# Audio tower on eight cores: convolution in groups of four, and a new order of work up to the first attention rounds

### Which function is being tuned?

```python
# x: 32 sequences x 500 x 64
win = jnp.concatenate([x[:, i:i + 496, :] for i in range(5)], axis=-1)
y = relu(jnp.einsum('btk,ok->bto', win, W) + b)                  # 128 channels
mean = jnp.mean(y, axis=(0, 1)); var = jnp.mean((y - mean) ** 2, axis=(0, 1))
h = (y - mean) * rsqrt(var + 1e-5) * gamma + beta                # over all 32 sequences
# attention on layernorm(h): 8 heads of 16 dims
q, k, v = (gelu(ln @ Ww.T + bw) for Ww, bw in ((Wq, bq), (Wk, bk), (Wv, bv)))
o = softmax(q @ k.T / 4) @ v
h = h + gelu(o @ Wo.T + bo)
# a switching LSTM of four modules over layernorm(h), 496 steps one after another
logits = concat(h_t, c_t, x_t) @ W_sel.T + b_sel; s = argmax(logits)
g = x_t @ W_ih[s].T + h_t @ W_hh[s].T + b_ih[s] + b_hh[s]
h = h + outputs
```

### Which lines change?

The convolution runs in seven groups of four sequences and two last groups of two, over eight PSUM banks, and TensorE no longer waits for the bias vector ahead of it. The inverse root of the first normalisation is an addition on VectorE and a power on GpSimd (power holds -0.5), as the second one has it already, so the square root and its reciprocal are gone there, and the table of Gelu is loaded at the start of the stage. The rests of k move from GpSimd to VectorE. The score groups of the first two rounds stand between and behind the projections. The splits of the fourth sequence stand in the first rounds of the loop. Fewer filling matmuls (keep_clock) stand in the normalisation, and four stand among the scores. The diff, cut to its core:

```diff
-            cps = [ps(f"conv{i}", on=p) for i in range(4)]
-            fill0 = ps("fill0", on=p)
+            BANKS = 8
+            cps = [ps(f"conv{i}", on=p) for i in range(BANKS)]
             END_FILL = 24
-            s_tok, s_par, s_eps = sem("conv_weights_loaded"), sem("params_loaded"), sem("eps_set")
+            s_tokw, s_tok, s_par, s_eps = (sem(n) for n in ("conv_weights_loaded", "conv_params_loaded", "params_loaded", "eps_set"))
             s_x = [sem(f"x_loaded{i}") for i in range(PIECES)]
             s_x0 = [sem(f"x_loaded_first{i}") for i in range(2)]
...
-                    at = n * T_IN
-                    if n >= 2:
-
-                        pe.wait_ge(s_x[n // 2], 32)
-                    if n >= 4:
-
-                        pe.wait_ge(s_relu, n - 2)
-                    for i in range(2):
-                        if n == 0:
+                pe.wait_ge(s_tokw, 16)
+
+                for n, group in [(n, 4) for n in range(0, B_ALL - 4, 4)] + [(B_ALL - 4, 2), (B_ALL - 2, 2)]:
+                    for i in range(n, n + group):
+                        at = i * T_IN
+                        if i < 2:
                             pe.wait_ge(s_x0[i], 32)
+                        elif i % 2 == 0:
+                            pe.wait_ge(s_x[i // 2], 32)
+                        if i >= BANKS:
+
+                            pe.wait_ge(s_relu, i - BANKS + 1)
                         for tap in range(2):
-                            nc.tensor.matmul(cps[(n + i) % 4][:, 0:T], tokw[:, tap, :], X[:, at + i * T_IN + 2 * tap:at + i * T_IN + 2 * tap + T],
-                                             start=tap == 0, stop=False)
-
-                    for i in range(2):
-                        rows = slice(i * D, (i + 1) * D)
-                        nc.tensor.matmul(cps[(n + i) % 4][:, 0:T], tokw[rows, 2, :], X[rows, at + i * T_IN + 4 - i:at + i * T_IN + 4 - i + T],
+                            nc.tensor.matmul(cps[i % BANKS][:, 0:T], tokw[:, tap, :], X[:, at + 2 * tap:at + 2 * tap + T], start=tap == 0, stop=False)
+
+                    for i in range(n, n + group):
+                        at, up = i * T_IN, i % 2
+                        rows = slice(up * D, (up + 1) * D)
+                        nc.tensor.matmul(cps[i % BANKS][:, 0:T], tokw[rows, 2, :], X[rows, at + 4 - up:at + 4 - up + T],
                                          start=False, stop=True).then_inc(s_conv, 1)
 
                 pe.wait_ge(s_z, 1)
+                pe.wait_ge(s_relu, B_ALL - BANKS + 1)
                 for _ in range(END_FILL):
-                    nc.tensor.matmul(fill0[:, :], busy[:, 0:C], busy[:, :], start=True, stop=True)
+                    nc.tensor.matmul(cps[0][:, :], busy[:, 0:C], busy[:, :], start=True, stop=True)
 
             @block.gpsimd
...
                 def seq(n, par):
 
                     act.wait_ge(s_conv, n + 1)
                     at_least(act, s_st, n - 1)
-                    nc.scalar.activation(relu_out(n), cps[n % 4][:, 0:T], ACT.Relu, bias=tokv[:, 0:1]).then_inc(s_relu, 1)
+                    nc.scalar.activation(relu_out(n), cps[n % BANKS][:, 0:T], ACT.Relu, bias=tokv[:, 0:1]).then_inc(s_relu, 1)
 
...
+                sp.wait_ge(s_split, 3)
+                stack_part(0, 0, 0, 1)
                 sp.wait_ge(s_split, 4)
-                stack_part(0, 0, 0, 1)
                 stack_part(0, 0, 0, 2)
...
                             last = nc.tensor.matmul(to[0:m, c * C:(c + 1) * C], XH[:, n, c * Q:c * Q + m], aw[:, 2, :], start=False, stop=True)
                         last.then_inc(s_pr, 1)
 
-                for _ in range(2):
-                    keep_clock(pr[0], 512)
-                centred(0)
-                keep_clock(pr[0], 512)
-                centred(1)
-                keep_clock(pr[0], 512)
-                variance(0)
-                centred(2)
-                keep_clock(pr[0], 512)
-                spread(0)
-                variance(1)
-                centred(3)
-                keep_clock(pr[0], 512)
-                spread(1)
-                variance(2)
-                project(0, 0)
-                spread(2)
-                variance(3)
-                project(0, 1)
-                spread(3)
...
                     last.then_inc(s_tb, 1)
 
-                for g in range(2):
-                    for k in range(4):
-                        scores(g, k)
-                max_rows(0)
+                keep_clock(pr[0], 512)
+                centred(0)
+                centred(1)
+                keep_clock(pr[0], 512)
+                variance(0)
+                variance(1)
+                centred(2)
+                spread(0)
+                spread(1)
+                centred(3)
+                variance(2)
+                for j in range(3):
+                    project(0, j)
+                spread(2)
+                project(1, 0)
+                project(1, 1)
+                variance(3)
+                project(1, 2)
+                spread(3)
+                project(2, 0)
+                project(2, 1)
+                scores(0, 0)
+                project(2, 2)
+                scores(0, 1)
+                for j in range(3):
+                    project(3, j)
+                    if j < 2:
+                        scores(0, 2 + j)
+                for k in range(4):
+                    scores(1, k)
+                    keep_clock(o_bank[0], 512)
+                    if k == 1:
+                        max_rows(0)
                 for g in range(ROUNDS):
...
-                def deviation(n):
-
-                    act.wait_ge(s_var, n + 1)
-                    nc.scalar.activation(sd[:, n, 0, :], wide[n % 2][0:CH, T:T + NCH], ACT.Sqrt, bias=eps[0:CH, 0:1]).then_inc(s_sd, 1)
-
                 def to_sbuf(n):
...
-                deviation(3)
-                nc.scalar.preload_act_table(ACT.Gelu)
-                to_sbuf(2)
-                gelu(0, 0)
-                to_sbuf(3)
-                gelu(0, 1)
-                cast_k(0, 0)
-                gelu_v(0)
-                for n in range(1, B):
+                for n in range(B):
                     gelu(n, 0)
-                    cast_k(n - 1, 1)
                     gelu(n, 1)
                     cast_k(n, 0)
                     gelu_v(n)
-                cast_k(B - 1, 1)
+                    if n < 2:
+                        to_sbuf(2 + n)
+                    if n + 1 < B:
+                        cast_k(n, 1)
 
                 nc.scalar.preload_act_table(ACT.Exp)
...
                         if g % 2 == 0 and k == 3 and g >= 2:
                             take_o(g // 2 - 1)
+                        if g == 1 and k == 3:
+                            cast_k(B - 1, 1)
...
 
-                def inverted(n):
-
-                    dve.wait_ge(s_sd, n + 1)
-                    nc.vector.reciprocal(sd[:, n, 1, :], sd[:, n, 0, :]).then_inc(s_rs, 1)
+                def guarded(n):
+
+                    dve.wait_ge(s_var, n + 1)
+                    nc.vector.tensor_scalar(sd[:, n, 0, :], wide[n % 2][0:CH, T:T + NCH], EPS, None, ALU.add).then_inc(s_sd, 1)
...
 
-                def split_q(n):
+                def split_q(n, i):
                     q, pa, r = qs[0][n % 2], parts[0][n], rest[0][n % 2]
...
-                    nc.vector.tensor_scalar(pa[:, 0, :], q[:, :], 0.25, None, ALU.mult).then_inc(s_split, 1)
-                    dve.wait_ge(s_split, 4 * n + 1)
-                    nc.vector.scalar_tensor_tensor(r[:, :], q[:, :], 0.25, pa[:, 0, :], ALU.mult, ALU.subtract).then_inc(s_split, 1)
...
+                        nc.vector.tensor_scalar(pa[:, 0, :], q[:, :], 0.25, None, ALU.mult).then_inc(s_split, 1)
+                    if i == 1:
+                        dve.wait_ge(s_split, 4 * n + 1)
+                        nc.vector.scalar_tensor_tensor(r[:, :], q[:, :], 0.25, pa[:, 0, :], ALU.mult, ALU.subtract).then_inc(s_split, 1)
+                    if i == 2:
+                        dve.wait_ge(s_split, 4 * n + 2)
+                        nc.vector.tensor_copy(pa[:, 1, :], r[:, :]).then_inc(s_split, 1)
+                    if i == 3:
+                        dve.wait_ge(s_split, 4 * n + 3)
...
+
+                def rest_k(n, i):
+                    k, pa, r = qs[1][n % 2], parts[1][n], rest[1][n % 2]
+
+                    dve.wait_ge(s_kc, 2 * n + 1 + i)
+                    if i == 0:
+                        nc.vector.tensor_tensor(r[:, :], k[:, :], pa[:, 0, :], ALU.subtract).then_inc(s_kr, 1)
+                    else:
+                        nc.vector.tensor_tensor(pa[:, 2, :], r[:, :], pa[:, 1, :], ALU.subtract).then_inc(s_kr, 1)
 
                 def row_max(g, k):
...
 
-                for g in range(2):
-                    for k in range(4):
-                        row_max(g, k)
-                    split_q(2 + g)
+                for n in range(B):
+                    affine(n)
+                guarded(0)
+                guarded(1)
+                xhat(0)
```

(132 more changed lines are left out.)

### Where does the old version spend its time?

One profiled execution on the slowest core, in us unless ns is written; L12 is line 12 of the kernel. 1 busy time (PEld: TensorE's weight loads), 2 busy tenths in 40 slices (PEclk: granted clock), 3 DMA queues, 4 the chain that ended last, 5 costly groups with the idle time before them and its releaser, 6 DMA issues.

```text
span 1399.4 us, 100244 instructions; the slowest of 8 cores (1390.5 to 1399.4 us)
## 1 busy us (share of the span) xinstructions
PE 1375.9 (98%) x45657; PEld 1121.3 (80%) x45657; DVE 626.3 (45%) x2803; ACT 698.7 (50%) x3731; POOL 127.5 (9%) x476
## 2 busy tenths in 40 slices
PE   7998999999999999999999999999999999999999
PEld 3355776788888888888888888888888888888887
DVE  1446885344444444444444444444444444444443
ACT  2246887344444444444444444444444444444444
POOL 5004221100000000000000000000000000000000
PEclk9997999999999999999999999999999999999999
DMA  9302210000000000000000000000000000000000
GB/s 217 108 1 71 66 48 3 4 2 2 0 2 0 2 0 2 0 2 0 0 2 0 2 0 2 0 2 0 2 0 3 0 2 0 2 0 2 0 2 1
DMA packets 14209, 19.60 MB, mean 14 GB/s; under 512 B 3084, under 2 KB 11676, under 8 KB 13852
## 3 DMA queue, kind: packets, MB, share of 16 engines
q1 hardware_dynamic: 14108, 18.46, 4.8%
HBM read 11.34 MB, written 1.02 MB: 9 GB/s over the span
## 4 chain that ended last, share of the span: by engine, by line
PE 90%; issue 1%; ACT 1%; DVE 1%; POOL 0%; POOLq 0%; DVEq 0%; ACTq 0%
PE bank L622 28%; PE bank L645 8%; PE bank L655 8%; PE bank L629 8%; PE bank L650 8%; PE bank L640 7%; PE bank L587 6%; PE bank L635 5%; PE bank L951 2%; PE bank L594 2%; PE bank L925 2%; PE bank L965 2%; PE bank L580 1%; PE bank L973 1%; ACT q_stack L1100 1%
## 5 line engine op out<-in xcount | busy, mean ns | idle before, releaser
L622 PE MATMUL bank<-wh,hs 128*16 128x68 f32 (+7 forms) x15840 | 433.3, 250 | 0.5 <-DVE hs L788 0.3
L769 DVE TENSOR_SCALAR sel<-kc,behind 128x8 f32<-128x8 f32 x495 | 114.3, 231 | 423.5 <-ACT over L744 423.5
L622 PEld LDWEIGHTS bank<-wh,hs 128*16 128x16 f32 (+3 forms) x15840 | 294.4, 99 | 10.8 <-issue 0.5
L744 ACT ACTIVATE over<-bank 128x4 f32<-128x4 f32 x495 | 86.2, 174 | 348.0 <-PE bank L622 348.0
L629 PE MATMUL bank<-wh,hs 128*16 128x128 f32 (+3 forms) x3960 | 199.3, 273 | 0.0
L755 ACT ACTIVATE tc<-bank 128x4 f32<-128x4 f32 x496 | 85.9, 173 | 207.3 <-PE bank L640 207.3
L645 PEld LDWEIGHTS bank<-sel,rest 128*64 128x64 f32 x1980 | 105.4, 134 | 79.4 <-DVE sel L769 28.6
L788 DVE SCALAR_TENSOR_TENSOR hs<-bank,tc 128x4 f32<-128x4 f32 x496 | 80.7, 163 | 170.3 <-ACT tc L755 170.3
L748 ACT ACTIVATE rest<-bank 128x128 f32<-128x128 f32 x496 | 138.2, 279 | 33.7 <-PE bank L676 4.3
L587 PE MATMUL bank<-wx,rest 128*32 128x128 f32 (+1 forms) x4000 | 154.0, 248 | 0.6 <-issue 0.6
L655 PE MATMUL bank<-rest,sel 128*24 128x64 f32 (+3 forms) x3960 | 152.9, 226 | 0.0
(11 more groups left out here) (148 smaller groups left out, 1730.7 us busy)
## 6 DMA issues: line engine op xcount, KB each, us to landing
X<-x_dram SPq DMA_DIRECT2D x29, 250.0 KB, 10.6
q_stack<-parts SPq DMA_DIRECT2D x48, 62.0 KB, 2.6
k_stack<-parts SPq DMA_DIRECT2D x48, 62.0 KB, 2.6
wx<-w_ih_dram SPq DMA_DIRECT2D x1, 1040.0 KB
wh<-w_hh_dram SPq DMA_DIRECT2D x1, 1040.0 KB
out_dram<-rest SPq DMA_DIRECT2D x15, 64.0 KB, 1.6
X<-x_dram SPq DMA_DIRECT2D x4, 125.0 KB, 4.0
kc<-consts_dram SPq DMA_DIRECT2D x1, 282.0 KB, 16.7
```

The costliest lines, as they stand in the source:

```text
L622: made.append(nc.tensor.matmul(bank[32 * s:32 * s + m, 0:n], hs[:, at:at + m], wh[:, s, half, cols], start=False, stop=True, skip_group_ch ...
L769: nc.vector.tensor_scalar(sel[tt][:, ROW * nxt:ROW * (nxt + 1)], const(K_PICK)[:, ROW * tt:ROW * (tt + 1)], behind[:, 0:1], 0.5, ALU.is_gt ...
```

### What were the times without the change?

| what | value |
|---|---|
| measured time, median of 3 runs | 1400.83 us (1399.2 to 1402.27) |
| time of the profiled execution | 1401.19 us |
| span of its slowest core (core 0) | 1399.4 us |
| spans of the other cores | 1390.5 to 1396.7 us |
| mean granted clock, core 0 / the others | 0.990 / 0.993 to 0.996 |
| TensorE busy in the span | 1375.9 us (98%) |
| TensorE busy, 0 to 84 us | 76.67 us |
| TensorE busy, 117 to 127 us | 5.50 us |
| VectorE busy, 117 to 127 us | 9.66 us |
| VectorE, one score maximum (128x496) | 672 ns |
| GpSimd, one rest of k (two kinds) | 1202 and 1232 ns |

### Faster or slower?

The kernel now needs 0.82% less time.

| | before | after |
|---|---|---|
| median of the timed runs | 1399.79 us | 1388.11 us |
| ratio, 95% interval | | 0.9918 (0.9905 to 0.9931) |
| profiled execution | 1401.19 us | 1387.79 us |
| its slowest core | core 0, 1399.4 us | core 2, 1386.0 us |
| its other cores | 1390.5 to 1396.7 us | 1383.8 to 1385.1 us |

The account below looks back on a forecast made before the run. TensorE was taken to bound the convolution, and a chain over three engines, then VectorE, the way into the rounds. 1400.8 - 2.9 (passages) - 0.6 (first matmul) - 9 (stage) + 1 (rounds) = 1389.3 us; range 1381 to 1396 us.

Parts of the forecast that it names:

- Fewer passages between full and half height in the convolution, 2.9 us: Convolution: passages between full-height and half-height matmuls fall from 32 to 18, each 0.21 us, taking 2.9 us off.
- An earlier first matmul, 0.6 us: Start of the convolution: not waiting for the bias vector's transfer starts the first matmul about 0.6 us earlier.
- A table load of 1.28 us taken out of the chain: Between convolution and rounds: the Gelu load between statistics and third and fourth sequence, 1.28 us, moves ahead of the stage.
- VectorE's maxima and splits pace the way into the rounds: Before the rounds: VectorE alternates four score maxima (2.4 us) with four splitting steps (2.2 us) while TensorE waits.
- The last split moved behind the stage as a part of the gain: Between convolution and rounds: moving the last split behind the stage helps bring the scores about 9 us earlier.
- 9 us in that stage: Between convolution and attention rounds: a score group, before at 126.82 us, would come about 9 us earlier.
- The first maxima moved between the projections as a part of the gain: Between convolution and rounds: placing the first maxima between the projections helps bring the scores about 9 us earlier.
- Six k rests as 4 us more work for VectorE in the stage: Between convolution and rounds: six k rests, about 0.7 us each, add 4.2 us to VectorE's work.
- 1 us given back in the rounds: Attention rounds: VectorE takes 3.8 us more work beside a nearly full TensorE; 1 us of the gain is lost.
- Some core will still draw a low clock: Core 0 lost some 3 us at clock 0.66; part returns, but some core still draws a low clock.
- The way to the other side, a clock at half because of fewer fills in the normalisation: Before the projections: clock falls to half, TensorE work takes 15 us more, about 1404 us; chance of slower 0.04.

### Why was the prediction right, and which of its steps were not?

The prediction gave 1389 us with a range of 1381 to 1396 us, and the kernel took 1388.11 us against 1399.79 us before. The main cause has two parts. The shorter convolution is the larger: put alone into the kernel before it took 1392.7 us against 1400.4 us. The rest is the new order of work into the attention rounds together with the new inverse root, and it takes both: with the old order put back (all first scores behind the projections, the splits between and behind the maxima, the first row of maxima turned last) the changed kernel took 1392.8 us, and with the old square root and its table load put back 1391.9 us, both against 1388.1 us. Each is thus back to within 1 us of what the convolution gives alone.

- **Fewer passages between full and half height in the convolution, 2.9 us: right.** Four sequences took 8.71 us (from 24.64 to 33.35 us on core 2 after) instead of twice 4.555 us (two pairs took 9.11 us, from 60.42 to 69.53 us on core 0 before). That is 0.40 us less in each of seven groups, 2.8 us.
- **An earlier first matmul, 0.6 us: too small.** The step that failed was to compare the bias vector's transfer with the last input of the first pair. The first matmuls need the first sequence alone, and the later of its two transfers is issued three slots ahead of the bias vector's. The first matmul came 1.9 us earlier on core 1 (7.33 to 5.45 us) and 2.1 us earlier on the average of the cores. With this, the convolution ended 4.8 us earlier on that average, not 3.5 us.
- **A table load of 1.28 us taken out of the chain: right, and worth more than its length.** With the square root, the load and the fourth variance ahead of the first projection put back, the first scores came 1.3 us later on core 1, and a low clock behind them added 1.5 us.
- **VectorE's maxima and splits pace the way into the rounds: right.** With the old order put back into the changed kernel, the distance from the convolution's end to the first Gelu behind the rounds grew from 144.8 us (core 1) to 151.0 us (core 0 of that kernel). In that kernel TensorE waited 2.00 us in the second set of scores for VectorE, which split the third sequence first, and turned the first row of maxima only behind that set, 2.6 us after it was ready.
- **The last split moved behind the stage as a part of the gain: not shown.** With the old order put back the splits of the last sequence begin when the first row of maxima is already being turned (115.56 against 115.39 us), so the first exponential does not wait for them; and in the rounds they show no price of their own: the rounds took 108.7 us with these splits in them and 108.8 us with the splits ahead of them (changed kernel with the k rests back on GpSimd; kernel before with fills), both at full clock. No run moved them alone.
- **9 us in that stage: too large, above all for an ordinary core.** The step that failed was to size it on core 0, the slowest, which alone had a clock of 0.66 between 100 and 110 us as well. The prediction meant the distance from the convolution's end to one group of scores, the third of the third set and not, as it says, the fourth of the second. From the slowest core before (core 0) to the slowest after (core 2) it fell from 43.61 to 35.66 us, 7.95 us; on core 1 from 40.71 to 35.48 us, 5.2 us.
- **The first maxima moved between the projections as a part of the gain: wrong, or about 1 us.** With the first scores and their maxima behind the projections again, executions with no die at a lower clock took 1388.5 to 1389.4 us, and the first exponential moved by 0.3 us.
- **Six k rests as 4 us more work for VectorE in the stage: no cost to be seen.** With them back on GpSimd the kernel took 1388.5 us. The first exponential came 1.1 us later there, as GpSimd's last rest stood ahead of its split of the first maxima, and the rounds took 1.2 us less.
- **1 us given back in the rounds: the size was right, the balance was not.** 1.2 us is what the rounds gained when two of the rests left VectorE. But the half clock that stood over the first rounds before is gone, which is worth 1.7 us (three filling matmuls behind each of the first eight score groups of the kernel before kept the clock and shortened the rounds from 110.5 to 108.8 us), so the rounds became 0.6 us shorter.
- **Some core will still draw a low clock: right, but it counted for less.** The slowest core lay 5.0 us over the median core before (3.6 us on another chip) and 1.8 us after. The convolution part alone brought it to 2.5 us: 37 of 136 core spans of the kernel before had a mean clock of 0.995 or less, and none of 32 with that part. A part of this came back later: in the second normalisation core 1's clock was 0.91 between 232 and 252 us, and the distance there grew from 19.2 to 20.4 us.
- **The way to the other side, a clock at half because of fewer fills in the normalisation: did not happen.** Core 2's clock was 1.00 between 90 and 110 us. With the old inverse root and the same few fills seven of eight cores did draw a low clock, but from the first scores on and not ahead of the projections, after a wait for the stacked parts of 2.1 us on core 1 in place of 1.2 us, and that kernel took 1391.9 us.

The total came out right partly by luck: the stage was sized too large, on one core with an extra low clock, while the start of the convolution was undersized and the slowest core's distance to the others, some 3 us, was not in the sum. What is left open is why an otherwise unchanged way into the rounds, moved by 5 us, drew no further low stretches in the convolution part alone; the four executions show that it is so and not why. Nor was it tried what the fewer fills in the normalisation and the four fills among the scores do by themselves.

### What carries over to other kernels?

Where one time of eight cores counts, split a forecast into what an ordinary core gains and what the slowest core loses on top: here 8.9 us and some 3 us of 11.7 us. Where an engine alternates work that the next stage waits for (maxima) with work that only a later round needs (splits), keep the second from standing between the first, and let a result that is ready (the first row of maxima) be used before TensorE turns to work that must still wait. Undone together with the place of the first scores this cost 4.7 us here (1392.8 against 1388.1 us), and without it the new inverse root and the k rests on VectorE moved nothing. In the one run that kept the clock with fills alone, in front of work that is waited for, the fills cost what the clock gave.

### What did the runs show of the hardware that was not expected?

- Ten microseconds at a granted clock of 0.50 (1.2 GHz), half of them beside a VectorE that is waited for, cost 1.7 us in the rounds, and removing them with fills left the slowest core's time where it was (1400.21 against 1400.4 us).
- How long TensorE waited ahead of the first scores does not tell by itself whether a low clock follows. In the changed kernel waits of 1.35 and 1.37 us on cores 4 and 6 were followed by a clock of 0.69 and 0.71 between 103 and 108 us, and waits of 1.34 and 1.35 us on cores 0 and 2 by 1.00. With the old inverse root seven of eight cores fell behind waits of 2.09 to 2.28 us, and core 7 stayed at 1.00 behind one of 2.09 us.
- The power on GpSimd, 124x4 elements, takes about 1.0 us (two of them 2.00 us on core 2 of the changed kernel; the mean of four on core 1 is 1.17 us), four times the 0.26 us of the square root on ScalarE and more than that and the reciprocal's 0.18 us together. The kernel is faster with it all the same, 1388.1 against 1391.9 us; the table of Gelu is then loaded at 83.89 us on core 1, where ScalarE waits for TensorE in any case. The line is from core 2 of the changed kernel:

```profile
86.78 2.00 POOL L1252 TENSOR_TENSOR sd<-sd,power 124x4 f32<-124x4 f32 x2 [44.76 <-DVE sd L1131]
```
